# Down products of a sorted expert layer: six passes of 88 rows become five of 128, with 48 inner columns held twice

## What was changed

hid gets 256 columns: 0 to 127 and 128 to 175 as before, 48 columns of the latter a second time at 192 to 239, made by a second, smaller VectorE product; the rest is zero. It is turned as two halves of 128 columns, so the second turned half holds inner rows 128 to 175 at partitions 0 to 47 and again at 64 to 111. In w_hi, the second half of the down rows holds the high part of the weights at partitions 0 to 47 and the low part at 64 to 111. One pass with that half gives high*high and high*low at once. The down products are five passes of 128 rows; the first transpose waits for the first VectorE product and the second for the second. The 48 weight rows are loaded twice, GpSimd zeroes that half of the stage first, and VectorE zeroes hid's spare columns. pos_h, a table used during routing, now shares hid's memory.

```diff
--- before.py
+++ after.py
@@ -32,7 +32,8 @@
     NTILE = PAIRS // P
     NCUT = E - 1
     NSTEP = NTILE + NCUT
-    IH = I // 2
+    IB = I - P
+    DUP = 64
     GU = 2 * I
     WE = GU + H
     EH = E // 2
@@ -42,7 +43,7 @@
     AHEAD = 10
     FAR = 65536.0
     JC = 8
-    assert C == D == 32 and KT == 2 and E == 8 and IH <= P and PAIRS % P == 0
+    assert C == D == 32 and KT == 2 and E == 8 and 0 < IB <= 48 and PAIRS % P == 0
 
     x_v = x.rearrange("(g q) c t -> (q c) g t", q=Q)
     out_v = out.rearrange("(g q) c t -> (q c) g t", q=Q)
@@ -77,7 +78,6 @@
         z_rows = rows_sb[:, KT * TOK:KT * TOK + G * H].rearrange("p (g h) -> p g h", g=G)
         z_in = rows_sb[:, :].rearrange("p (n h) -> p n h", h=H)
         silu_g = sb("silu_g", [P, 2, I])
-        hid = sb("hid", [P, 2, I])
         xr_sb = sb("xr_sb", [P, G, E])
         ident = sb("ident", [P, P])
         rank = sb("rank", [P, E])
@@ -86,7 +86,8 @@
         count_run = sb("count_run", [P, E, G], BF16)
         ones = sb("ones", [P, P], BF16)
         pos_iota = sb("pos_iota", [P, P])
-        pos_h = sb("pos_h", [P, P, JC], F16)
+        hid = sb("hid", [P, 2, H])
+        pos_h = hid[:, :, :].rearrange("p n h -> p (n h)").bitcast(F16).rearrange("p (s j) -> p s j", j=JC)
         tile_iota = sb("tile_iota", [P, NTILE])
         tile_h = sb("tile_h", [P, NTILE, 2 * G], F16)
         tok_iota = sb("tok_iota", [P, G])
@@ -147,7 +148,7 @@
         ps_b = four_banks("ps_b")
         zt_bank = [ps_a[:, n, 0:KT * P] for n in range(2)]
         gu_bank = [ps_a[:, 2 + n, 0:GU] for n in range(2)]
-        ht_bank = [ps_b[0:IH, n, 0:KT * P] for n in range(2)]
+        ht_bank = [ps_b[:, n, 0:KT * P] for n in range(2)]
         y_bank = [ps_b[:, 2 + n, 0:H] for n in range(2)]
         M = D // Q
         xt_bank = [ps_b[:, n, :] for n in range(2 * KT)]
@@ -230,7 +231,7 @@
         sum_done = sem("sum_done")
         stored = sem("stored")
 
-        CONST_IDENT, CONST_DIAG, CONST_BELOW, CONST_IOTA = 2, 3, 5, 9
+        CONST_IDENT, CONST_DIAG, CONST_BELOW, CONST_IOTA, CONST_STAGE = 2, 3, 5, 9, 10
 
         def split_piece(n):
             half, k = divmod(n, KT)
@@ -244,13 +245,13 @@
             e0, k = split_piece(n)
             return gu_stage[:, k, e0:e0 + EH, :, :].rearrange("p e n i -> p e (n i)")
 
-        def d_table(table, n):
+        def d_table(table, n, ps=slice(0, P)):
             e0, k = split_piece(n)
-            return table[0:IH, k, e0 * WE:(e0 + EH) * WE].rearrange("p (e w) -> p e w", w=WE)[:, :, GU:WE]
-
-        def d_staged(n):
+            return table[ps, k, e0 * WE:(e0 + EH) * WE].rearrange("p (e w) -> p e w", w=WE)[:, :, GU:WE]
+
+        def d_staged(n, ps=slice(0, P)):
             e0, k = split_piece(n)
-            return d_stage[0:IH, k, e0:e0 + EH, :]
+            return d_stage[ps, k, e0:e0 + EH, :]
 
         def columns_first(copy, half, *how):
             ds = slice(half * D // 2, (half + 1) * D // 2)
@@ -287,8 +288,14 @@
                                  ).then_inc(gu_in[n], DMA)
             for n in range(2 * KT):
                 e0, k = split_piece(n)
-                sp.dma_start(d_staged(n), w_down[e0:e0 + EH, k * IH:(k + 1) * IH, :]
-                             .rearrange("e p h -> p e h")).then_inc(d_in[n], DMA)
+                if k == 0:
+                    sp.dma_start(d_staged(n), w_down[e0:e0 + EH, 0:P, :].rearrange("e p h -> p e h")
+                                 ).then_inc(d_in[n], DMA)
+                else:
+                    sp.wait_ge(consts, CONST_STAGE)
+                    for at in (0, DUP):
+                        sp.dma_start(d_staged(n, slice(at, at + IB)), w_down[e0:e0 + EH, P:I, :]
+                                     .rearrange("e p h -> p e h")).then_inc(d_in[n], DMA)
             for c in range(CH):
                 sp.wait_ge(z_done, 2 * (c + 1))
                 sp.dma_start(z_view[:, c * GC:(c + 1) * GC, :], z_rows[:, c * GC:(c + 1) * GC, :]
@@ -339,6 +346,8 @@
             pool.iota(slot_iota[:, :], pattern=[[P, NTILE]], base=0, channel_multiplier=1,
                       allow_small_or_imprecise_dtypes=True).then_inc(consts, 1)
 
+            pool.memset(d_stage[:, 1, :, :], 0.0).then_inc(consts, 1)
+
             def gather(t):
                 pool.indirect_dma_start(
                     out=z_in[:, t, :], out_offset=None, in_=z_dram,
@@ -376,7 +385,7 @@
                 act.activation(gu_table(w_hi, n), gu_staged(n), ACT.Copy).then_inc(gu_hi_done, 1)
 
             def high_parts_down(n):
-                act.wait_ge(d_in[n], DMA)
+                act.wait_ge(d_in[n], DMA if n % KT == 0 else 2 * DMA)
                 act.activation(d_table(w_hi, n), d_staged(n), ACT.Copy).then_inc(d_hi_done, 1)
 
             xt_from_psum(0)
@@ -423,7 +432,7 @@
             def activate(t):
                 act.wait_ge(gu_ready, t + 1)
                 if t >= 2:
-                    act.wait_ge(hid_done, t - 1)
+                    act.wait_ge(hid_done, 2 * (t - 1))
                 act.activation(silu_g[:, t % 2, :], gu_bank[t % 2][:, 0:I], ACT.Silu).then_inc(silu_done, 1)
 
             def y_from_psum(t):
@@ -436,7 +445,7 @@
                 act.wait_ge(ht_ready, t + 1)
                 if t >= 2:
                     act.wait_ge(y_ready, t - 1)
-                act.activation(ht_hi[0:IH, t % 2, :, :].rearrange("p k s -> p (k s)"),
+                act.activation(ht_hi[:, t % 2, :, :].rearrange("p k s -> p (k s)"),
                                ht_bank[t % 2], ACT.Copy).then_inc(hhi_done, 1)
 
             zt_high(0)
@@ -505,8 +514,13 @@
 
             def low_parts_down(n):
                 dve.wait_ge(d_hi_done, n + 1)
-                dve.tensor_tensor(d_table(w_lo, n), d_staged(n), d_table(w_hi, n).bitcast(F32),
-                                  ALU.subtract).then_inc(d_lo_done, 1)
+                if n % KT == 0:
+                    dve.tensor_tensor(d_table(w_lo, n), d_staged(n), d_table(w_hi, n).bitcast(F32),
+                                      ALU.subtract).then_inc(d_lo_done, 1)
+                else:
+                    twice = slice(DUP, DUP + IB)
+                    dve.tensor_tensor(d_table(w_hi, n, twice), d_staged(n, twice), d_table(w_hi, n, twice).bitcast(F32),
+                                      ALU.subtract).then_inc(d_lo_done, 1)
 
             for n in range(2):
                 low_parts_gate_up(n)
@@ -580,6 +594,8 @@
             dve.tensor_scalar(gather_idx[:, :], inv_bits, TOK - 1, None, ALU.bitwise_and).then_inc(gidx_done, 1)
             routed(dve.tensor_scalar(row_int[:, :], inv_bits, PAIRS - 1, None, ALU.bitwise_and))
 
+            dve.wait_ge(hot_ready, 5)
+            routed(dve.memset(hid[:, :, I:H], 0.0))
             dve.wait_ge(raw_ready, 1)
             dve.tensor_tensor(gu_table(w_lo, 2), raw_third, gu_table(w_hi, 2).bitcast(F32),
                               ALU.subtract).then_inc(gu_lo_done, 1)
@@ -603,16 +619,18 @@
                 dve.wait_ge(silu_done, t + 1)
                 if t >= 2:
                     dve.wait_ge(ht_ready, t - 1)
-                dve.tensor_tensor(hid[:, t % 2, :], gu_bank[t % 2][:, I:GU], silu_g[:, t % 2, :], ALU.mult
+                dve.tensor_tensor(hid[:, t % 2, 0:I], gu_bank[t % 2][:, I:GU], silu_g[:, t % 2, :], ALU.mult
                                   ).then_inc(hid_done, 1)
+                dve.tensor_tensor(hid[:, t % 2, P + DUP:P + DUP + IB], gu_bank[t % 2][:, I + P:GU],
+                                  silu_g[:, t % 2, P:I], ALU.mult).then_inc(hid_done, 1)
 
             def ht_low(t):
                 dve.wait_ge(hhi_done, t + 1)
                 if t >= 2:
                     dve.wait_ge(y_ready, t - 1)
-                dve.tensor_tensor(ht_lo[0:IH, t % 2, :, :].rearrange("p k s -> p (k s)"),
+                dve.tensor_tensor(ht_lo[:, t % 2, :, :].rearrange("p k s -> p (k s)"),
                                   ht_bank[t % 2],
-                                  ht_hi[0:IH, t % 2, :, :].rearrange("p k s -> p (k s)").bitcast(F32),
+                                  ht_hi[:, t % 2, :, :].rearrange("p k s -> p (k s)").bitcast(F32),
                                   ALU.subtract).then_inc(hlo_done, 1)
 
             zt_low(0)
@@ -781,7 +799,7 @@
             def gate_up(t):
                 parts = [(zt, w, k) for zt, w in ((zt_hi, w_hi), (zt_hi, w_lo), (zt_lo, w_hi)) for k in range(KT)]
                 if t >= 2:
-                    pe.wait_ge(hid_done, t - 1)
+                    pe.wait_ge(hid_done, 2 * (t - 1))
                 pe.wait_ge(zhi_done, t + 1)
                 for m, (zt, w, k) in enumerate(parts):
                     if m == 2 * KT:
@@ -791,25 +809,28 @@
                 last.then_inc(gu_ready, 1)
 
             def hid_transposed(t):
-                pe.wait_ge(hid_done, t + 1)
+                pe.wait_ge(hid_done, 2 * t + 1)
                 if t >= 2:
                     pe.wait_ge(hhi_done, t - 1)
                     pe.wait_ge(hlo_done, t - 1)
```

(15 more changed lines are left out.)

## What the kernel has to compute

```python
def _L0_cond_ref(x, conditions, weights):
    w = weights[conditions]                      # 200 matrices of 32x32
    return jnp.einsum('bct,bcd->bdt', x, w)

def _L0_ffn_ref(x, Wr, Wg, Wu, Wd):              # H = 256, I = 176, E = 8, K = 2
    router_logits = jnp.einsum('bsh,he->bse', x, Wr)
    probs = jax.nn.softmax(router_logits.astype(jnp.float32), axis=-1)
    topk_w, topk_idx = jax.lax.top_k(probs, K)
    topk_w = topk_w / jnp.sum(topk_w, axis=-1, keepdims=True)
    onehot = jax.nn.one_hot(topk_idx, E, dtype=topk_w.dtype)
    combine = jnp.einsum('bsk,bske->bse', topk_w, onehot)
    g = jnp.einsum('bsh,ehi->besi', x, Wg)
    u = jnp.einsum('bsh,ehi->besi', x, Wu)
    h = jax.nn.silu(g) * u
    y = jnp.einsum('besi,eih->besh', h, Wd)
    out = jnp.einsum('bse,besh->bsh', combine.astype(x.dtype), y)
    return out

x = x + _L0_ffn_ref(_L0_cond_ref(x, itok_B_1_198, L0_cond_weights), Wr, Wg, Wu, Wd)
```

## Baseline

| what | value |
|---|---|
| time, median of 3 runs | 157.32 us |
| the profiled execution, time / span | 157.84 us / 156.1 us |
| busy: PE / PEld / DVE / ACT / POOL | 120.1 / 111.4 / 91.2 / 75.9 / 76.5 us |
| PE busy in 60 to 115 us | 55.00 of 55.00 us, at a granted clock of 1.00 |
| DVE and ACT busy in 60 to 115 us | 28.20 and 31.12 us |
| down passes (L811) | 6 x 39, mean of one 279 to 321 ns |
| hid transposes (L799) | 2 x 39, mean of one 296 ns |

### Profiler output for the unedited kernel

The page is one execution under the profiler, slowest core; times in us unless marked ns, Lnnn a source line. Parts: engine busy times, 40 slices in busy tenths (PEclk is TensorE's granted clock), DMA queues, the critical chain, the costliest instruction groups (busy, mean ns, idle before and its releaser), DMA issues.

```text
span 156.1 us, 3066 instructions
## 1 busy us (share of the span) xinstructions
PE 120.1 (77%) x854; PEld 111.4 (71%) x854; DVE 91.2 (58%) x239; ACT 75.9 (49%) x194; POOL 76.5 (49%) x85
## 2 busy tenths in 40 slices
PE   5799897980599998999999999999999997000000
PEld 5699895770478997999999999999999996000000
DVE  1154889899576767545454555455545453038993
ACT  3116998898035555555555565565555654000000
POOL 2800000003887777777777777777777644200000
PEclk9999999995559999999999999999999999755555
DMA  2999988570323333233333332323473200089996
GB/s 80 288 252 347 343 223 266 192 272 6 94 68 101 103 105 101 69 101 101 103 101 97 101 103 96 105 92 101 161 273 110 91 18 15 8 278 339 377 383 235
DMA packets 21291, 24.59 MB, mean 158 GB/s; under 512 B 2517, under 2 KB 19162, under 8 KB 21276
## 3 DMA queue, kind: packets, MB, share of 16 engines
q1 hardware_dynamic: 13436, 11.55, 23.7%
q0 software_dynamic: 3488, 8.66, 17.9%
q10 hardware_dynamic: 4352, 4.20, 7.7%
HBM read 15.08 MB, written 9.31 MB: 156 GB/s over the span
## 4 chain that ended last, share of the span: by engine, by line
PE 62%; DVE 14%; DMA 14%; ACT 3%; issue 2%; SPq 1%; ACTq 1%; DVEq 0%; POOLq 0%
PE ps_a L789 24%; PE ps_b L811 16%; PE ps_b L799 7%; PE ps_a L777 5%; DMA d_stage<-y_dram 4%; PE ps_a L694 3%; DMA x_sb<-x 3%; DMA z_dram<-rows_sb 3%; DVE x_sb L669 3%; DVE x_sb L664 2%; PE ps_a L730 2%; DVE w_lo L503 2%; PE ps_b L685 2%; DMA rows_sb<-z_dram,gather_idx 2%; DVE w_lo L508 1%
## 5 line engine op out<-in xcount | busy, mean ns | idle before, releaser
L343 POOL DMA_INDIRECT rows_sb<-z_dram,gather_idx x32 | 33.3, 1040 | 39.2 <-DMA z_dram<-rows_sb 29.7
L350 POOL DMA_INDIRECT y_dram<-cond_diag,scatter_idx x39 | 38.7, 993 | 16.0 <-issue 9.1
L613 DVE TENSOR_TENSOR ht_lo<-ps_b,ht_hi 88x256 fp32r<-88x256 f32 x39 | 16.4, 421 | 21.4 <-ACT ht_hi L439 21.4
L427 ACT ACTIVATE silu_g<-ps_a 128x176 f32<-128x176 f32 x39 | 12.4, 317 | 27.0 <-PE ps_a L789 27.0
L789 PE MATMUL ps_a<-w_hi,zt_hi 128*128 (+1 forms) x78 | 23.4, 382 | 0.6 <-ACT zt_hi L420 0.6
L606 DVE TENSOR_TENSOR hid<-ps_a,silu_g 128x176 f32<-128x176 f32 x39 | 13.3, 341 | 17.4 <-ACT silu_g L427 16.1
L433 ACT ACTIVATE cond_diag<-ps_b 128x256 f32<-128x256 f32 x39 | 15.0, 384 | 13.2 <-PE ps_b L811 12.9
L789 PE MATMUL ps_a<-w_lo,zt_hi 128*128 (+1 forms) x78 | 19.5, 331 | 0.0
L789 PE MATMUL ps_a<-w_hi,zt_lo 128*128 (+1 forms) x78 | 19.3, 328 | 0.0
L811 PE MATMUL ps_b<-w_hi,ht_hi 88*128 (+1 forms) x78 | 18.7, 321 | 0.6 <-ACT ht_hi L439 0.6
L598 DVE TENSOR_TENSOR zt_lo<-ps_a,zt_hi 128x256 fp32r<-128x256 f32 x39 | 16.5, 424 | 1.9 <-ACT zt_hi L420 1.7
(11 more groups left out here) (127 smaller groups left out, 176.6 us busy)
## 6 DMA issues: line engine op xcount, KB each, us to landing
x_sb<-x SPq DMA_DIRECT2D x4, 512.0 KB, 6.1
z_dram<-rows_sb SPq DMA_DIRECT2D x4, 512.0 KB, 3.7
gu_stage<-y_dram SPq DMA_DIRECT2D x8, 256.0 KB, 7.2
d_stage<-y_dram ACTq DMA_DIRECT2D x8, 256.0 KB, 8.2
out<-x_sb ACTq DMA_DIRECT2D x8, 256.0 KB, 5.5
gu_stage<-w_gate SPq DMA_DIRECT2D x4, 352.0 KB, 5.0
gu_stage<-w_up SPq DMA_DIRECT2D x4, 352.0 KB, 6.1
d_stage<-w_down SPq DMA_DIRECT2D x4, 352.0 KB
```

Source lines behind the costliest of these rows:

```text
L343: pool.indirect_dma_start(out=z_in[:, t, :], out_offset=None, in_=z_dram, in_offset=bass.IndirectOffsetOnAxis(ap=gather_idx[:, t:t + 1], a ...
L350: pool.indirect_dma_start(out=y_dram, out_offset=bass.IndirectOffsetOnAxis(ap=scatter_idx[:, t:t + 1], axis=0), in_=y_sb[:, t % YB, :], in ...
L613: dve.tensor_tensor(ht_lo[0:IH, t % 2, :, :].rearrange("p k s -> p (k s)"), ht_bank[t % 2], ht_hi[0:IH, t % 2, :, :].rearrange("p k s -> p ...
```

## A guess before measuring

It took the chain through silu, product and transposes, as long as TensorE's, to bound the step: 0.06 + 0.02 - 0.02 = 0.06 us, 2.3 over 39; first steps may add 0.2 to 0.5. 157.3 + 2.5 = 159.8 us, range 157.3 to 162.2.

## On the chip

The edit cost 3.4% of the run time.

The changed kernel takes 163.41 us (162.0 to 166.97, 4 runs) against 157.06 us for the kernel before (156.35 to 158.13, 4 runs): the ratio is 1.0341, 95% interval 1.0273 to 1.0410. It is slower by 3.4%, about 5 to 6 us. The profiled execution took 163.72 us. The medians in this document are of all runs and the ratios of the fast ones alone, since a kernel now and then runs in a slower state (166.97 us is such a run), so a ratio is not quite the quotient of the two medians beside it.

The account below looks back on a forecast made before the run.

Parts of the forecast that it names:

- The dropped pass is worth nothing: Expert loop: one down pass of six, worth 0.115 us, runs inside the wait for hid; credited at most 0.02 us a step.
- The rival, 4.5 us gained: Expert loop: down passes hold the transposes, second multiply hides; most of 4.5 us comes off, 153.5 us; over 1% faster: 0.09.
- The cost of the second product: Expert loop: 48-column VectorE multiply takes 0.21 us; the second transpose waits for it and starts 0.06 us later.
- a late second transpose: Hid transposes: the second waits for the second product, 0.16 us instead of about 0.10 us, so 0.06 us a step.
- wider loads: Hid transposes: each turned half loads 128 columns instead of 88, put at 0.01 to 0.03 us more a step.
- 0.02 us of credit: Expert loop: the most credited per step for the removed down pass, since the product for the transposes comes no sooner.
- the second product ready 0.16 us behind the first: VectorE: 48 columns take 0.21 us, and the next operation begins 0.05 us before the recorded end of the one ahead.
- halving 0.20 us: Hid transposes: both fill 0.20 us, 84.12 to 84.32, so the second would have started after about 0.10 us.
- 39 steps at 0.06 us: Expert loop: the net loss of 0.06 us a step, 2.3 us over 39 steps.

## Review

### Why the prediction was right in its direction and wrong in its size

The change drops one of six TensorE passes in each of 39 steps and has VectorE make 48 columns of the hidden tile a second time, for which the second of two transposes waits. The forecast was 159.8 us (157.3 to 162.2), slower than 157.3; measured were 163.41 us against 157.06.

**Main cause.** The second product and the wait of the second transpose for it lengthen a step by 0.11 us, from 2.21 to 2.32 us (the median of steps 9 to 31), while the dropped pass gives nothing back. Both halves are shown: added alone to the kernel before, the product and its wait lengthen the step to 2.33 us and the time by 1.3% (0.5 to 2.0%); taken out of the changed kernel, with the old hand-over, they leave a step of 2.21 us and a time equal to that of before, 158.02 against 157.93 us. The two tested apart thus give 1.3% and 0.3%, and the whole change 3.4% (2.7 to 4.1%): what makes up the difference is in part open. With the product taken out but the semaphore raised by two at once, the product started 0.05 us later behind the silu, the step was 2.27 us and the time still 2.2% longer than before.

**The dropped pass is worth nothing: right.** The forecast read from the timeline that the silu and the product end at about the moment when the down passes end. With one down pass left out of the kernel before, the step stayed at 2.21 us, the time at 0.997 of the time before (0.992 to 1.002), and TensorE's weight load stood idle for 0.18 us where the pass had been. In the kernel before, TensorE was recorded as busy in 55.00 of 55.00 us, and still a pass could go with no gain.

**The rival, 4.5 us gained: did not happen.** It needed the transposes to be held by the passes. The transposes start 0.40 us behind the product in both kernels, and still 0.39 us with a down pass left out of the kernel before.

**The cost of the second product: mis-sized.** The forecast took 0.06 us for a late second transpose and 0.02 us for wider loads, less 0.02 us of credit; measured were 0.11 us. The parts:

- It made the second product ready 0.16 us behind the first. Recorded, it ends 0.12 us behind, and the two weight loads start 0.11 us apart.
- It let the second transpose of the kernel before start 0.10 us behind the first, by halving 0.20 us. But there the second load starts 0.04 us behind the first. Both readings were 0.05 to 0.06 us too high, so their difference, 0.06 us, came out close to the measured 0.07 by luck.
- It held the distance to the next pass as a matter of the transposes alone. This is the missed step of the forecast: between the transposes and the pass stands a register instruction for the address of the weights, and the forecast put what it costs at nothing. With the weight addresses fixed in the program (kernels that compute some rows with the wrong expert), the changed kernel has 0.21 us from the first transpose to the next pass and a step of 2.20 us, and the kernel before has 2.17 us. The whole price of the change is then 0.03 us a step, less than forecast. With addresses from registers it is 0.11 us, so 0.08 of the 0.11 us come from the work on addresses.

The traces show how. In the kernel before, the register instruction starts 0.10 to 0.11 us behind the first transpose's weight load, while the transposes still run, and the next pass's load starts 0.09 us behind it. After the change it starts 0.10 us behind the second transpose's load, which itself had to wait for the second product, and the pass again follows 0.09 us later: 0.31 us from the first load to the pass's instead of 0.20. These are medians of steps 9 to 31, and in none of these steps did it start earlier than that. The order was the same with only the second product added to the kernel before. Without the second product it started 0.11 us behind the first load, even where the second transpose kept its wait, which was then already met. So the register instruction ran only behind the last transpose that had to wait. With the addresses fixed no register instruction is left there: the second load was then just as late (0.11 us behind the first instead of 0.04), but the next pass's load came only 0.04 us later (0.19 instead of 0.15). That order and its price are measured; what in TensorE's sequencer makes it so is not.

The Trainium skill, Perfetto Trace Analysis, section Sequencer Loop, says that the sequencer pushes engine instructions into a queue and starts control instructions itself. By that alone the register instruction could start while a transpose in the queue still waits; here it never did, and the measurement decides.

**Wider weight loads: right that they are small.** The loads between 60 and 110 us (count, busy us, mean ns, idle before), of the kernel before and then of the kernel after, with the second product in the last line:

```profile
L811 PEld LDWEIGHTS ps_b<-w_hi,ht_lo 88*128 88x128 f32 x44 | 6.7, 188 | 0.0
...
L799 PEld LDWEIGHTS ps_b<-ident,hid 128*88 128x88 f32 x44 | 3.6, 122 | 1.4 <-DVE hid L606 0.2
```

```profile
L832 PEld LDWEIGHTS ps_b<-w_hi,ht_lo 128*128 128x128 f32 x44 | 6.8, 189 | 0.0
...
L819 PEld LDWEIGHTS ps_b<-ident,hid 128*128 128x128 f32 x42 | 5.3, 139 | 4.2 <-DVE hid L622 4.2
...
L624 DVE TENSOR_TENSOR hid<-ps_a,silu_g 128x48 f32<-128x48 f32 x21 | 4.2, 198 | 0.0
```

A turned half of 128 columns loads in 139 instead of 122 ns. The down passes' loads take 188 and 189 ns with 88 and with 128 rows, and a pass of 128 rows costs no more than one of 88: five take 0.59 us of the chain that ended last, and six of 88 rows took 0.70. The Trainium skill, TensorE: Matmul & The Clock Gate, section LDWEIGHTS (loading the stationary operand), says that the time of a load goes by its columns and not by its rows. The trace agrees on the rows, but the time is not in proportion to the columns: 45% more of them took 14% longer. The second product took 198 ns, where the forecast had 210.

**The rest of the miss.** The figures are of the profiled executions, 157.84 us before and 163.72 after. 39 steps at 0.06 us were forecast as 2.3 us and the loop grew by 3.73 us: 1.37 us in its first 10 steps, 2.14 us in the next 21 and 0.22 us in the last 7, whose addresses are constants (2.20 against 2.17 us a step). The first 10 steps can't be put down to the second product alone: without it, and with the old hand-over, they were still 0.9 us longer than before, but began 1.4 us earlier. The part before the loop was 0.63 us longer; 0.42 us of that is there at the first transposes of x (6.02 against 5.60 us), before the added zero fill of GpSimd (7.41 us). The first silu came between 42.1 and 44.1 us in the four kernels with the changed start, and between 42.8 and 44.1 us in the four with the old one. So it is no effect of the change that these runs can show. The time outside the span was 3.02 us in the profiled execution after the change (2.2 and 2.4 in two others) and 1.7 us in the one of the kernel before. It was also 1.7 to 1.8 us with only the second product added to the kernel before, and about 2.0 us in the changed kernel with fixed addresses and in seven of ten executions without the second product and with the old hand-over (3.0 to 3.4 in the others). So it goes with the changed start or layout more than with the second product. The forecast had no term for it. Its cause stays open, and it makes 0.5 to 1.3 us of the loss.

### What to carry to other kernels

Ahead of removing work from an engine, read which chain of the step ends last, not how busy the engine is: here silu and product ended together with the passes, so a pass less could only turn into a wait, and a delay in the hand-over was paid in nearly every step. Anything that is added between the end of one engine's work and the next engine's start should be priced by leaving it out or adding it alone, since the price can depend on what stands behind the new wait in the waiting engine's program. Addresses from registers that cost 0.04 us a step in one kernel cost 0.12 in the other. When a wait is added to an engine, look for register instructions behind it in its program; the trace has their times, though its timeline leaves them out.

### What the runs showed of the hardware that was not expected

- A wait on the second of two transposes cost 0.11 us a step where the passes behind it take their addresses from registers, and 0.03 us where the addresses are constants.
- The register instruction ahead of a pass started 0.10 to 0.11 us behind the last transpose that really had to wait: behind the first of two before the change, behind the second after it, and 0.09 us ahead of the pass's weight load in both.
- With one product that raised its semaphore by two, and a second wait for the higher value, the product started 0.40 to 0.41 us behind the silu's start, against 0.35 us with an increment by one and no second wait. The second wait alone does not do it, since it was 0.35 us with two products that raised the semaphore by one each and that same wait; the cause is open. With the increment by two and the second wait the step was 2.27 against 2.21 us, and the ratio to the kernel before 1.022 against 1.003.
- With the weight addresses fixed in the program, the kernel before was 1.5% faster (ratio 0.9854, 0.9744 to 0.9964, over only 4 runs); it computes some rows with the wrong expert, so it tells the price of the addresses and is no kernel to use.
